# Turning 128-row tiles by transposing DMA transfers instead of TensorE

## The chip, the cores and the metric

The kernel runs on one core of a Trainium2 chip. The metric is the device time of one execution in microseconds (us). Before the change it is 1288.11 us, the median of 3 runs (1287.96 to 1288.36).

## The reference, cut to what matters

A feature matrix x of 1250 nodes by 1024 passes through four residual layers: a graph convolution, a mixture of eight experts with the best two per node, a two-layer graph network, and a gated network with quantised weights. Each begins with a row-wise layer norm. The change touches the first layer and the beginning of the second:

```python
x = x + _L0_gnn_ref(_layernorm(x), edge_index, W, b)
#   h = einsum('nd,od->no', layernorm(x), W) + b ; out = segment_sum(norm * h[col], row)
x = x + _L0_ffn_ref(_layernorm(x)[None], gate_w, w1, b1, w2, b2)[0]
#   logits = einsum('bsd,ed->bse', layernorm(x), gate_w); the two largest choose the experts
```

In both, the normed rows meet a matrix over their 1024 features. TensorE contracts over the partition, and the rows lie with nodes on the partitions, so each tile of 128 nodes must be turned: features onto partitions.

## The kernel before, in words

The 1250 nodes are NT = 10 tiles of 128. Every fp32 value is split into two fp16 parts, high and low, so a tile to be turned is 128 partitions by 2 x 1024 fp16 values, 512 KB. The program of each engine is written out by hand, in the order in which the engine runs it, with semaphores between engines; no planner moves anything. Function `front` holds all that the change touches.

Stage one runs over tiles t = 0 to 9. VectorE (DVE) writes one-hot matrices of edges (`edge`, lines 747 and 748), and TensorE (PE) multiplies them into counts of edges (`count`, line 542). A tile has four fixed rounds u = 0 to 3 and a data-dependent number of further turns before the fourth: here short tiles have one further turn, long tiles two. All further turns share one buffer: DVE may write it again only when PE has read it. In round u of tile t, PE also does a quarter of the products of the tile before, `linear(t - 1)` (line 578), and some small transposes of the counts (`flips`, lines 556 and 559). In round 1 (round 2 for tile 0) it does `turn(t)`: 16 transposes of 128x128 (line 535) of the normed tile `n16` into two PSUM banks, which ScalarE (ACT) copies into `xT` in `put` (line 422). Before it ACT norms the tile (lines 412 and 417) and DVE takes the low part (`split`, line 720). `xT` has two places; `n16` has one.

Stage two is the graph sum and the choice of experts. For n = 0 to 9 and h = 0, 1 PE makes `product(n, h)` (line 623, 20 matmuls from n = 3 on); DVE adds it to x (`arrive`, lines 906 to 911); GpSimd (POOL) makes the root; ACT norms (`norm_row`, lines 486 and 489); DVE takes the low part (`row_lo`, line 916). PE then turns tile j by `turn_hi` and `turn_lo` (lines 632 and 641, 8 transposes each), ACT and DVE copy the two halves out into `feat` (`feature_hi` line 495, `feature_lo` line 922), and PE makes `logits(j)` (lines 653 and 654), a half product or more later. DVE chooses the experts (`choose`), PE ranks them (`ranks`, line 664), DVE computes the places (`settle`), and POOL scatters the normed rows to the buffer `xs` in DRAM (`send`, line 383). The turns of tiles 0 to 8 stand in PE's program after products (3,1), (4,0), (4,1), (5,0), (5,1), (6,1), (7,1), (8,1) and (9,1); that of tile 9 stands after the last product. The expert stage begins by loading rows from `xs`, when the last scatter has landed.

SyncE (SP) issues the loads. Its order is: edges, x tiles 0 to 4, weights and bias; then three transfers of 3.5 MB each that fill `xs` with zeros (line 298); then the x tiles 5 to 9, each once its place in X is free, and tiles 0 to 4 again (line 284); in stage two a store of each normed tile to `rows` (line 327).

Of the kernel before, what the change touches and what calls it, by code (L numbers as in the profile page):

```python
# [26 lines left out]
P = 128  # L27
F32 = mybir.dt.float32
F16 = mybir.dt.float16
# [51 lines left out]
def gnn_ffn_kernel(nc, x, src, dst, l0_w, l0_b, gate, w1, b1, w2, b2, s0, n0, c0, s1, n1, c1, wg, wu, wd, dst_rows, out):  # L81
    ctx = ExitStack()
    with ctx:
# [73 lines left out]
        def front():  # L157


            with ExitStack() as c:  # L160
# [70 lines left out]
                x_ps = [ps[:, 3, :].bitcast(F16), ps[:, 4, :].bitcast(F16)]  # L231
# [12 lines left out]
                names = "flipped flip_out deg_part own_ok deg_ok dinv_ok stats moments root n32_ok hi_ok lo_ok turned x_out w_hi w_lo"  # L244
                (flipped, flip_out, deg_part, own_ok, deg_ok, dinv_ok, stats, moments, root, n32_ok, hi_ok, lo_ok, turned, x_out, w_hi,
# [9 lines left out]
                x_in = [sem(f"x_in{r}") for r in range(NT)]  # L255
                stored = [sem(f"rows_stored{s}") for s in range(MR)]
# [18 lines left out]
                def _(sp):  # L275
# [20 lines left out]
                    sp.wait_ge(blank, 1)  # L296
                    for r in range(3):
                        sp.dma_start(xs[7 * r * P:7 * (r + 1) * P, :].rearrange("(r p) d -> p r d", p=P),
                                     m32.unsqueeze(1).to_broadcast([P, 7, D])).then_inc(filled, 16)
                    for j in range(5, NT):  # L300

                        sp.wait_ge(n32_ok, j - 4)
                        rows_in(j, j - 5)
                    for j in range(5):

                        sp.wait_ge(n32_ok, j + 6)
                        rows_in(j, j)
# [17 lines left out]
                    for j in range(NT):  # L325
                        sp.wait_ge(m_lo, j + 1)
                        sp.dma_start(rows[j * P:(j + 1) * P, :], m16[j % MR][:, :, :].rearrange("p h d -> p (h d)").bitcast(F32)).then_inc(stored[j % MR], 16)
# [74 lines left out]
                def _(act):  # L402
# [4 lines left out]
                    def norm(j):  # L407
# [37 lines left out]
                    put(0)  # L445
                    for t in range(1, NT):
# [6 lines left out]
                        put(t)  # L453
# [37 lines left out]
                    def feature_hi(j):  # L491
                        act.wait_ge(m_turned, 2 * j + 1)
# [12 lines left out]
                    feature_hi(0)  # L505
                    norm_row(2)
                    expert_hi(3)
                    feature_hi(1)
                    norm_row(3)
                    feature_hi(2)  # L510
                    norm_row(4)
                    feature_hi(3)
                    odds(0)
                    feature_hi(4)
# [3 lines left out]
                    for j in range(5, NT):  # L518
                        feature_hi(j)
# [7 lines left out]
                def _(pe):  # L527
                    def turn(j):
                        pe.wait_ge(lo_ok, j + 1)
                        if j:  # L530

                            pe.wait_ge(x_out, 2 * j)
                        for h in range(2):
                            for k in range(KD):
                                mm = pe.transpose(x_ps[h][:, k * P:(k + 1) * P], n16[:, h, k * P:(k + 1) * P], ident[:, :])
                        mm.then_inc(turned, 1)

# [24 lines left out]
                    def linear(j, some):  # L562

                        for i in some:
# [10 lines left out]
                            if i == 0:  # L575
                                pe.wait_ge(x_out, 2 * j + 2)
# [17 lines left out]
                    for t in range(NT):  # L594
                        n = pe.value_load(span_i[t:t + 1, 0:1], min_val=1, max_val=CH)
                        for u in range(LEAST):
# [13 lines left out]
                            if u == (1 if t else 2):  # L610
                                turn(t)
# [1537 lines left out]
```

## Time and profile before

| | us |
|---|---|
| median of 3 runs | 1288.11 (1287.96 to 1288.36) |
| the profiled execution | 1284.92 |
| its span | 1283.2 |
| busy in the span: PE / DVE / ACT / POOL | 1196.7 / 669.2 / 427.2 / 147.6 |
| mean granted clock of TensorE | 0.977 of full speed |

The span runs from the first to the last instruction of the profiled execution, and the rows below give times from its start. An engine's busy time counts instructions in work. In a timeline row the bracket says how long the engine was idle before the instruction, and which instruction released it.

### The profile page before, as it was taken

To read this page: it belongs to the slowest core of one execution; us is meant where nothing else is said; L and a number is where in the kernel's file an instruction comes from. 1 tells how busy PE (TensorE), PEld (TensorE's weight loads), DVE (VectorE), ACT (ScalarE), POOL (GpSimd) and SP (SyncE) were. 2 spreads that over 40 slices of the span, in tenths; PEclk is the share of its full clock that TensorE was granted. 3 is DMA by queue.
4 is the path that set the end of the run, shared out by engine and by line. 5 is a ranking of instruction groups with operands and counts; after the bars stand their busy time and mean duration, and the time that the engine had idled before them with its cause. 6 is when DMAs were issued, how large, how long until landed. Compare 5 with 4: busy or idle time off the path is not lost.

```text
span 1283.2 us, 18022 instructions
## 1 busy us (share of the span) xinstructions
PE 1196.7 (93%) x7204; PEld 638.2 (50%) x7204; DVE 669.2 (52%) x1342; ACT 427.2 (33%) x547; POOL 147.6 (12%) x235
## 2 busy tenths in 40 slices
PE   3899889998699999998899999999999999999994
PEld 2455445454466666664444555555444444444441
DVE  7877775887365555555663432231334443444343
ACT  4444444544454444443554112322112011111110
POOL 3000000143000000003521000000000121112100
PEclk9999999999799999999999999999999999999996
DMA  9600113154887777665641212321122200011001
GB/s 369 263 18 30 34 33 129 50 214 181 315 293 241 237 235 238 226 217 176 210 168 43 83 48 66 116 82 34 66 99 82 99 1 33 33 50 50 33 17 45
DMA packets 53225, 159.02 MB, mean 124 GB/s; under 512 B 6122, under 2 KB 6506, under 8 KB 53136
## 3 DMA queue, kind: packets, MB, share of 16 engines
q1 hardware_dynamic: 35760, 94.17, 21.0%
q0 software_dynamic: 9024, 33.56, 7.5%
q10 hardware_dynamic: 8352, 30.09, 6.8%
q8 instruction: 59, 0.97, 0.3%
q14 instruction: 30, 0.25, 0.1%
HBM read 109.68 MB, written 48.11 MB: 123 GB/s over the span
## 4 chain that ended last, share of the span: by engine, by line
PE 68%; DVE 2%; DMA 2%; issue 1%; ACT 1%; POOL 1%; DVEq 0%; ACTq 0%; SPq 0%
PE ps_t L1834 8%; PE ps_e L1331 8%; PE ps_t L1864 8%; PE ps_t L1816 8%; PE ps_e L1316 8%; PE ps_t L1789 7%; PE ps_t L1883 7%; PE ps_t L1826 7%; PE ps_t L1903 3%; PE ps_e L1299 2%; PE ps_t L1912 1%; PE ps_t L1776 1%; DMA BIG<-results,slot_i 0%; DMA BIG<-n 0%; PE ps_t L1873 0%
## 5 line engine op out<-in xcount | busy, mean ns | idle before, releaser
L1331 PE MATMUL ps_e<-BIG 128*128 128x512 f16 (+1 forms) x576 | 128.1, 380 | 0.0
L578 PE MATMUL ps_l<-BIG 128*128 128x512 f16 x480 | 114.2, 389 | 6.3 <-DVE BIG L731 3.9
L1364 DVE SCALAR_TENSOR_TENSOR BIG<-BIG 128x1024 f16<-128x1024 f32 x68 | 82.3, 1224 | 64.7 <-ACT BIG L1185 64.0
L1789 PE MATMUL ps_t<-BIG 128*128 128x512 f16 x480 | 108.6, 388 | 6.4 <-ACT BIG L1682 6.4
L1316 PE MATMUL ps_e<-BIG 128*128 128x336 f16 (+2 forms) x864 | 111.5, 291 | 1.5 <-ACT BIG L1190 0.8
L1864 PE MATMUL ps_t<-BIG,X 128*128 128x512 f16 x480 | 105.2, 380 | 0.0
L1834 PE MATMUL ps_t<-BIG,X 128*128 128x512 f16 x480 | 103.9, 380 | 0.0
L1816 PE MATMUL ps_t<-BIG 128*128 128x512 f16 (+2 forms) x576 | 103.1, 340 | 0.0
L1316 PEld LDWEIGHTS ps_e<-BIG 128*128 128x128 f16 x864 | 79.6, 98 | 33.2 <-ACT h L1197 1.1
L623 PE MATMUL ps_l<-BIG 128*128 128x512 f16 x400 | 88.4, 379 | 0.9 <-DVE BIG L896 0.9
L1331 PEld LDWEIGHTS ps_e<-BIG 128*128 128x128 f16 (+1 forms) x576 | 59.0, 104 | 59.0
L1883 PE MATMUL ps_t<-BIG,B 128*128 128x512 f16 x400 | 88.0, 380 | 0.0
L1826 PE MATMUL ps_t<-B,X 128*128 128x512 f16 (+2 forms) x480 | 86.1, 340 | 0.0
L1185 ACT ACTIVATE BIG<-BIG 128x1024 f16<-128x1024 f32 x68 | 70.2, 1047 | 28.9 <-DVE BIG L1384 20.2
L1789 PEld LDWEIGHTS ps_t<-BIG 128*128 128x128 f16 x480 | 47.3, 100 | 63.5 <-issue 8.7
L1816 PEld LDWEIGHTS ps_t<-BIG 128*128 128x128 f16 x576 | 56.2, 98 | 45.7
L1864 PEld LDWEIGHTS ps_t<-BIG,X 128*128 128x128 f16 x480 | 47.0, 98 | 56.6
L1834 PEld LDWEIGHTS ps_t<-BIG,X 128*128 128x128 f16 x480 | 47.0, 98 | 56.3
L578 PEld LDWEIGHTS ps_l<-BIG 128*128 128x128 f16 x480 | 46.2, 100 | 56.5 <-issue 5.0
L1826 PEld LDWEIGHTS ps_t<-B,X 128*128 128x128 f16 x480 | 46.8, 98 | 38.0
L150 POOL TENSOR_SCALAR rstd<-mv 128x1 f32<-128x1 f32 x40 | 16.7, 417 | 407.7 <-DVE mv L145 342.0
L1883 PEld LDWEIGHTS ps_t<-BIG,B 128*128 128x128 f16 x400 | 38.7, 98 | 45.1
(246 smaller groups left out, 1553.7 us busy)
## 6 DMA issues: line engine op xcount, KB each, us to landing
BIG<-w SPq DMA_DIRECT2D x60, 512.0 KB, 4.4
xs<-BIG SPq DMA_DIRECT2D x3, 3584.0 KB, 31.7
X<-x SPq DMA_DIRECT2D x18, 512.0 KB, 8.1
results<-BIG ACTq DMA_DIRECT2D x16, 512.0 KB, 4.6
stage_t<-s SPq DMA_DIRECT2D x32, 256.0 KB, 3.4
g_row<-xs ACTq DMA_DIRECT2D x14, 512.0 KB, 4.5
rows<-BIG SPq DMA_DIRECT2D x10, 512.0 KB, 2.6
xres<-X ACTq DMA_DIRECT2D x10, 512.0 KB, 4.0
```

What stands on the lines that cost most here:

```text
L578: mm = pe.matmul(h_ps[:, h, :], xT[:, j % 2, a, k, :], w[:, k, b, h * HALF:(h + 1) * HALF], start=bool(first and (j or i % 3 == 0)), stop= ...
L623: return pe.matmul(sum_ps(2 * n + h), B0[:, m, n * P:(n + 1) * P], N[:, m, a, h * HALF:(h + 1) * HALF], start=(m == 0 and a == 0), stop=(m ...
L1185: act.activation(part, src, ACT.Copy, scale=WS).then_inc(w_hi, 1)
L1316: mm = pe.matmul(h_ps[m % 2][:, some], w1s[:, k, b, f * P:(f + 1) * P], xT[:, e % 2, a, k, some], start=(k == 0 and a + b == 0), stop=(k = ...
L1331: mm = pe.matmul(y_ps(m)[:, h * HALF:(h + 1) * HALF], hT[:, a, k, at:at + n], w2s[:, k, b, h * HALF:(h + 1) * HALF], start=(k == 0 and a + ...
L1364: dve.scalar_tensor_tensor(lo_, src, WS, hi_, ALU.mult, ALU.subtract).then_inc(w_lo, 1)
L1789: mm = pe.matmul(ps[:, 4 + 2 * (j % 2) + h, :], XT[:, k, a, j * P:(j + 1) * P], halves[:, h, k, b, :], start=(k == 0 and a + b == 0), stop ...
L1816: mm = pe.matmul(self_ps[:, c_:c_ + wd_], halves[:, 2 if i < 4 else 0, k, b, at], XT[:, k, a, c_:c_ + wd_], start=(k == 0 and a + b == 0), ...
L1826: mm = pe.matmul(agg_ps[:, c_:c_ + wd_], G0[:, j, a, i * P:(i + 1) * P], B1[:, j, c_:c_ + wd_], start=(j == 0 and a == 0), stop=(j == NT - ...
L1834: mm = pe.matmul(bank1(u), HT[:, j, a, k, :], halves[:, 1 + h, k, b, :], start=(k == 0 and a + b == 0), stop=(k == KD - 1 and a == 1))
L1864: mm = pe.matmul(ps[:, 2 + h, :], HT[:, n, a, k, :], halves[:, h, k, b, :], start=(k == 0 and a + b == 0), stop=(k == KD - 1 and a == 1))
L1883: mm = pe.matmul(ps[:, 4 + h, :], B1[:, m, n * P:(n + 1) * P], G1[:, m, a, h * HALF:(h + 1) * HALF], start=(m == 0 and a == 0), stop=(m == ...
```

## The change

The tiles of stage one and tiles 0 to 8 of stage two are turned by transposing DMA transfers of 512 KB from on-chip memory to on-chip memory, issued by SP, each with a semaphore of its buffer place. PE's `turn`, ACT's `put`, and for tiles 0 to 8 of stage two the PE turns and both copies are gone. Tile 9 of stage two is turned on PE as before. The three filling transfers go one each behind the transposes of tiles 2, 3 and 4.

```diff
--- SP
-                    sp.wait_ge(blank, 1)
-                    for r in range(3):
-                        sp.dma_start(xs[7 * r * P:7 * (r + 1) * P, :].rearrange("(r p) d -> p r d", p=P),
-                                     m32.unsqueeze(1).to_broadcast([P, 7, D])).then_inc(filled, 16)
-                    for j in range(5, NT):
-                        sp.wait_ge(n32_ok, j - 4)
-                        rows_in(j, j - 5)
-                    for j in range(5):
-                        sp.wait_ge(n32_ok, j + 6)
-                        rows_in(j, j)
+                    for j in range(NT):
+                        sp.wait_ge(lo_ok, j + 1)
+                        if j >= 2:
+                            sp.wait_ge(h_ok, 2 * j - 2)
+                        sp.dma_start_transpose(xT[:, j % 2, :, :, :].rearrange("p h k n -> p (h k) n"), n16.rearrange("p h d -> p (h d)")).then_inc(x_turned[j % 2], 16)
+                        if 2 <= j < 5:
+                            r = j - 2
+                            sp.wait_ge(blank, 1)
+                            sp.dma_start(xs[7 * r * P:7 * (r + 1) * P, :].rearrange("(r p) d -> p r d", p=P),
+                                         m32.unsqueeze(1).to_broadcast([P, 7, D])).then_inc(filled, 16)
+                        sp.wait_ge(n32_ok, j + 1)
+                        if j + 5 < NT:
+                            rows_in(j + 5, j)
+                        else:
+                            rows_in(j - 5, j - 5)
...
                     for j in range(NT):
                         sp.wait_ge(m_lo, j + 1)
+                        if j < NT - 1:
+                            if j >= 2:
+                                sp.wait_ge(logits_ok, j - 1)
+                            sp.dma_start_transpose(feat[:, j % 2, :, :, :].rearrange("p h k n -> p (h k) n"), m16[j % MR].rearrange("p h d -> p (h d)")).then_inc(f_turned[j % 2], 16)
                         sp.dma_start(rows[j * P:(j + 1) * P, :], ...).then_inc(stored[j % MR], 16)
--- ACT: norm, put, norm_row, feature_hi
-                            act.wait_ge(turned, j)
+                            act.wait_ge(x_turned[(j - 1) % 2], 16 * ((j - 1) // 2 + 1))
...
-                    def put(j):
-                        act.wait_ge(turned, j + 1)
-                        for h in range(2):
-                            act.activation(xT[:, j % 2, h, :, :].rearrange("p k n -> p (k n)"), x_ps[h], ACT.Copy).then_inc(x_out, 1)
...
-                            act.wait_ge(m_turned, 2 * (j - MR + 1))
+                            act.wait_ge(f_turned[(j - MR) % 2], 16 * ((j - MR) // 2 + 1))
...
                     for j in range(5, NT):
-                        feature_hi(j)
+                        if j == NT - 1:
+                            feature_hi(j)
--- PE: turn, linear, logits
-                    def turn(j):
-                        pe.wait_ge(lo_ok, j + 1)
-                        if j:
-                            pe.wait_ge(x_out, 2 * j)
-                        for h in range(2):
-                            for k in range(KD):
-                                mm = pe.transpose(x_ps[h][:, k * P:(k + 1) * P], n16[:, h, k * P:(k + 1) * P], ident[:, :])
-                        mm.then_inc(turned, 1)
...
-                                pe.wait_ge(x_out, 2 * j + 2)
+                                pe.wait_ge(x_turned[j % 2], 16 * (j // 2 + 1))
...
-                            if u == (1 if t else 2):
-                                turn(t)
...
-                        pe.wait_ge(f_hi, j + 1)
-                        pe.wait_ge(f_lo, j + 1)
+                        if j < NT - 1:
+                            pe.wait_ge(f_turned[j % 2], 16 * (j // 2 + 1))
+                        else:
+                            pe.wait_ge(f_hi, 1)
+                            pe.wait_ge(f_lo, 1)
...
-                            if (n, h) >= (3, 1) and (n < 6 or h):
-                                j = {(3, 1): 0, (4, 0): 1, (4, 1): 2, (5, 0): 3}.get((n, h), n - 1)
-                                turn_hi(j)
-                                turn_lo(j)
--- DVE: the calls feature_lo(0) to feature_lo(8) are gone, feature_lo(9) stays
```

## Rows read from the trace of the kernel before

**Rows 1.** The page's second part: busy tenths in 40 equal slices, PE alone.
```profile
PE   3899889998699999998899999999999999999994
```
**Rows 2.** The chain that ended last, in order of time: start, length, what.
```profile
325.04 3.49 DMA xs<-BIG,place_i
328.79 3.20 DMA g_row<-xs
332.04 4.73 PE ps_e L1299 x48
```
**Rows 3.** Busy time of each engine by stretches; last: PE clock, DMA share, GB/s.
```profile
20.00:40.00 20.00, 16.97 (x105) 9.46 (x106) 18.30 (x51) 14.28 (x15) 1.87 (x3) 0.91 1.02 416
320.00:340.00 20.00, 8.14 (x85) 6.84 (x86) 6.00 (x31) 3.79 (x7) 3.34 (x4) 0.58 0.82 305
```
**Rows 4.** Groups of instructions by line and form, from 0 to 400 us.
```profile
L535 PE MATMUL ps_l<-ident,BIG 128*128 128x128 f16 x160 | 11.4, 229 | 0.2
L422 ACT ACTIVATE BIG<-ps_l 128x1024 f16<-128x1024 f16 x20 | 19.3, 1018 | 2.0 <-PE ps_l L535 2.0
```
**Rows 5.** Timeline of a short tile (t = 4): start, length, engine, line, bracket.
```profile
92.04 0.26 DVE L747 TENSOR_SCALAR X<-BIG,edges 128x128 f16<-128x128 f16 x1 [1.31 <-issue]
96.59 1.23 DVE L720 TENSOR_TENSOR BIG<-BIG 128x1024 f16<-128x1024 f32 x1 [0.42 <-ACT BIG L417]
99.44 1.06 PE L535 MATMUL ps_l<-ident,BIG 128*128 128x128 f16 x16
100.33 2.75 PE L578 MATMUL ps_l<-BIG 128*128 128x512 f16 x12
107.78 0.26 DVE L747 TENSOR_SCALAR X<-BIG,edges 128x128 f16<-128x128 f16 x1 [1.30 <-issue]
108.03 2.32 PE L578 MATMUL ps_l<-BIG 128*128 128x512 f16 x10
```
**Rows 6.** Timeline of a long tile (t = 6).
```profile
127.73 2.75 PE L578 MATMUL ps_l<-BIG 128*128 128x512 f16 x12
143.99 0.26 DVE L747 TENSOR_SCALAR more_hot<-BIG,edges 128x128 f16<-128x128 f16 x1 [4.07 <-PE ps_l L542]
148.40 2.75 PE L578 MATMUL ps_l<-BIG 128*128 128x512 f16 x12
```
**Rows 7.** Timeline where tile 2 begins.
```profile
53.66 4.27 PE L578 MATMUL ps_l<-BIG 128*128 128x512 f16 x12 [3.92 <-DVE BIG L731]
```
**Rows 8.** Timeline of stage two, n = 7 (row_lo and turn of tile 6).
```profile
288.37 1.21 DVE L916 TENSOR_TENSOR BIG<-BIG 128x1024 f16<-128x1024 f32 x1
291.41 0.61 PE L632 MATMUL ps_l<-ident,BIG 128*128 128x128 f16 x8
292.36 4.48 PE L623 MATMUL ps_l<-BIG 128*128 128x512 f16 x20
296.67 0.17 PE L653 MATMUL ps_l<-gate,BIG 128*128 128x16 f16 x1
```
**Rows 9.** Timeline of stage two: row_lo and logits of tile 0.
```profile
247.35 1.18 DVE L916 TENSOR_TENSOR BIG<-BIG 128x1024 f16<-128x1024 f32 x1
254.98 0.17 PE L653 MATMUL ps_l<-gate,BIG 128*128 128x16 f16 x1
```
**Rows 10.** Timeline of stage two: row_lo and logits of tile 8, row_lo of tile 9.
```profile
308.32 1.21 DVE L916 TENSOR_TENSOR BIG<-BIG 128x1024 f16<-128x1024 f32 x1
313.95 0.17 PE L653 MATMUL ps_l<-gate,BIG 128*128 128x16 f16 x1 [1.50 <-ACT BIG L495]
317.09 1.22 DVE L916 TENSOR_TENSOR BIG<-BIG 128x1024 f16<-128x1024 f32 x1 [0.93 <-ACT BIG L489]
```
**Rows 11.** The page's DMA issues: what, queue, count, KB each, median us to landing; one timeline row of SP.
```profile
xs<-BIG SPq DMA_DIRECT2D x3, 3584.0 KB, 31.7
rows<-BIG SPq DMA_DIRECT2D x10, 512.0 KB, 2.6
...
309.56 0.32 SPq L327 DMA_DIRECT2D rows<-BIG  x1
```

More of the change, by code:

```diff
@@ L230, in front @@
                 cnt = flat[:, 0:4 * LOW]
-                x_ps = [ps[:, 3, :].bitcast(F16), ps[:, 4, :].bitcast(F16)]
                 h_ps = ps[:, 5:7, :]
@@ L243, in front @@
                 (e_in, b_in, x_pad, consts, edges_f, member_ok, there_ok, picked, span_ok, hot_ok, hot_used, more, more_used, cnt_free, cm_in, numbers, rows_ok, raw_ok, split_ok) = (sem(n) for n in names.split())
-                names = "flipped flip_out deg_part own_ok deg_ok dinv_ok stats moments root n32_ok hi_ok lo_ok turned x_out w_hi w_lo"
-                (flipped, flip_out, deg_part, own_ok, deg_ok, dinv_ok, stats, moments, root, n32_ok, hi_ok, lo_ok, turned, x_out, w_hi,
+                names = "flipped flip_out deg_part own_ok deg_ok dinv_ok stats moments root n32_ok hi_ok lo_ok w_hi w_lo"
+                (flipped, flip_out, deg_part, own_ok, deg_ok, dinv_ok, stats, moments, root, n32_ok, hi_ok, lo_ok, w_hi,
                  w_lo) = (sem(n) for n in names.split())
@@ L255, in front @@
                 x_in = [sem(f"x_in{r}") for r in range(NT)]
+                x_turned = [sem(f"x_turned{r}") for r in range(2)]
+                f_turned = [sem(f"f_turned{r}") for r in range(2)]
                 stored = [sem(f"rows_stored{s}") for s in range(MR)]
@@ L444, in _ @@
                         weight_hi(k)
-                    put(0)
                     for t in range(1, NT):
@@ L452, in _ @@
                         flip_back(t - 1, 1)
-                        put(t)
                         flip_back(t - 1, 2)
@@ L491, in feature_hi @@
                     def feature_hi(j):
-                        act.wait_ge(m_turned, 2 * j + 1)
+                        act.wait_ge(m_turned, 1)
                         if j >= 2:
@@ L504, in _ @@
                     norm_row(1)
-                    feature_hi(0)
                     norm_row(2)
                     expert_hi(3)
-                    feature_hi(1)
                     norm_row(3)
-                    feature_hi(2)
                     norm_row(4)
-                    feature_hi(3)
                     odds(0)
-                    feature_hi(4)
                     odds(1)
@@ L627, in turn_hi @@
                         pe.wait_ge(m_hi, j + 1)
-                        if j:
-                            pe.wait_ge(f_hi, j)
                         for k in range(KD):
@@ L636, in turn_lo @@
                         pe.wait_ge(m_lo, j + 1)
-                        if j:
-                            pe.wait_ge(f_lo, j)
                         for k in range(KD):
@@ L918, in feature_lo @@
                     def feature_lo(j):
-                        dve.wait_ge(m_turned, 2 * j + 2)
+                        dve.wait_ge(m_turned, 2)
                         if j >= 2:
@@ L973, in _ @@
                     arrive(3, 1)
-                    feature_lo(0)
                     row_lo(1)
@@ L977, in _ @@
                     arrive(4, 0)
-                    feature_lo(1)
                     choose(0)
@@ L981, in _ @@
                     arrive(4, 1)
-                    feature_lo(2)
                     choose(1)
@@ L985, in _ @@
                     arrive(5, 0)
-                    feature_lo(3)
                     row_lo(4)
@@ L990, in _ @@
                     arrive(5, 1)
-                    feature_lo(4)
                     choose(3)
@@ L1000, in _ @@
                         arrive(n, 1)
-                        feature_lo(n - 1)
                         settle(n - 2)
```

## The prediction

> **What bounds the kernel now.** I read the page's slices first: PE is busy for nine tenths or more nearly everywhere, with dents in the first 90 us and at 320 to 350 us [rows 1]. The chain of waits comes second: its last 950 us are PE work of the expert and later stages, and that work starts when the last scatter has landed and its rows are loaded, at 332.04 us [rows 2]. Nothing of the change lies behind that point, so whatever it does is an earlier or later start of the expert stage, carried through one to one. Third, the stretches: from 20 to 40 us DVE is busy 18.3 of 20 us and the DMA share is full; from 320 to 340 us PE is busy 8.1 us [rows 3]. So three pieces in front of 332 us have to be read on the timeline: stage one, stage two with PE full, and the tail between the last product and the last scatter.
>
> Stage one, short tiles. In tile 4 PE has no bracket, that is no idle time; the turn takes from 99.44 to 100.33, which is 0.89 us for 16 transposes [rows 5]. The 1.06 us of its row, and the 229 ns of one in the groups [rows 4], are longer only because ends overlap the next start. The tile's period is 107.78 - 92.04 = 15.74 us [rows 5]. Long tiles: DVE stands 4.07 us until PE has read the shared buffer, then fills it again, and PE waits for that; the turn lies ahead of this point on PE, so it delays the loop too. The period is 148.40 - 127.73 = 20.67 us [rows 6]. Before 53.66 us it is DVE that ends every wait; PE idles 3.92 us there for DVE's line 731 [rows 7].
>
> **Part one: the turns of stage one go.** Ten blocks of 16 transposes [rows 4]. Those of tiles 0 and 1 lie before 53.66 us, where PE has 3.92 us to spare: worth nothing [rows 7]. The other eight lie in PE's own loop: 8 x 0.89 = 7.1 us. What is late next in a short tile is DVE: of its 15.74 us it waited 0.42 for ACT [rows 5] and a little for ACT's flips (about 0.4, from the same timeline), so its own series is 14.9 us against PE's new 15.74 - 0.89 = 14.85. Four short tiles at some 0.05 us give back 0.2. Sum: 6.9 us, between 3.5 (if DVE holds every second tile) and 7.1. ACT loses 20 copies of 1018 ns [rows 4]; it bounds nothing in this stage but the 0.42 us named, so I count none of them.
>
> **Part two: the transposed tile must be there.** In tile 4 the low part is done at 96.59 + 1.23 = 97.82 and `linear(4)` starts at 108.03; with PE 0.89 earlier the transfer, from the semaphore to its landing, may take 9.3 us [rows 5]. In long tiles it is three to four more, by the same timeline. While the transfer is shorter than 9.3 us, the cost is nothing.
>
> **Part three: the turns of stage two go.** One block lasts from 291.41 to 292.36 less 0.06 for the rank products: 0.89 us again [rows 8]. Nine blocks go, but the ninth (tile 8) stands behind the last product, where it hides behind the norm of tile 9. The other eight are in PE's unbroken series: 7.1 us. DVE also loses 0.65 us a tile and POOL nothing; both had waits to spare.
>
> **Part four: the logits wait for the transfer.** There are three kinds of place. Call X the time from the low part's end to the landing. (a) Tile 0: low part done at 247.35 + 1.18 = 248.53, logits at 254.98, which move up by two blocks to 253.20: X may be 4.7 us [rows 9]. (b) Tiles 5 to 7: 288.37 + 1.21 = 289.58, logits at 296.67 - 0.89 = 295.78: X may be 6.2 us, and these three are a loop, since the next low part waits for PE's product: each excess is paid three times [rows 8]. (c) Tile 8: low part done at 309.53, logits at 313.95; behind them on DVE stand `choose(8)` and then the low part of tile 9, which waited 0.93 us for ACT anyway. So X may be 313.95 + 0.93 - 309.53 = 5.35 us [rows 10]. Behind a late `logits` on PE stands the next product, and everybody follows. The cost is (X - 4.7) + 3(X - 6.2) + (X - 5.35), each only where positive, and from 9.3 us also 4(X - 9.3) for the short tiles.
>
> **What X is.** No row shows an on-chip transposing transfer. The nearest is the plain store of the very same 512 KB by the same queue, 2.6 us; SP takes 0.32 us to issue it [rows 11]. That is the lower bound; nothing speaks for a transposed one being faster. The upper bound: if SP had to push the 16 blocks of 128x128 one after another with a full landing each, 16 x 2.6 = 42 us, which would cost (by the sum above, plus 29 us for each of the four long tiles) some 430 us. Between, I take twice the plain one, 5.3 us: the writes are cut into short pieces, and the issue takes longer, but both overlap. The row of the plain store is nearest in size, queue and buffer. Cost at 5.3: 0.6 us at tile 0, nothing else.
>
> Here the Trainium skill speaks with two voices. "Advanced Engine Details and Errata", section X-Bar Transpose (TRN2), says that such transfers are as fast as regular ones, some 350 to 400 GB/s; by that X would be the 2.6 us of the row, and the sum 0.6 us better. "VectorE: DVE Perf Modes", section The three transpose paths, gives 1309 ns for one 128x128 block by DMA against 390 ns on TensorE, and the rules below it advise TensorE where PSUM will do; 16 blocks in a row would be an estimated 21 us, with the same formula some 140 us slower than before; that is the far side of the slow rival below. On PE the trace has 0.89 us for 16 blocks in a stream, far below either.
>
> **Part five: the fill.** Three transfers of 3.5 MB leave the stretch 10 to 50 us, where DMA moves 416 GB/s [rows 3], so one takes 3670 KB / 416 = 8.8 us (its 31.7 us median is a landing behind another [rows 11]). Only x tile 5 stood behind them, needed past 90 us: no gain. Each now goes out behind transposes 2, 3, 4; the next transpose comes 15 us or more later, when the fill is through. If it weren't, a short tile would lose up to 8.8 + 5.3 - 9.3 = 4.8 us, twice: 9.6. The scatters wait for the fill only past 240 us. SP's other duties, the x tiles, have a whole tile of slack. I take nothing, and 0 to 10 us as bounds.
>
> **Sum.** 6.9 + 7.1 - 0.6 = 13.4 us. The profiled execution, 1284.92 us, would be 1271.5; the median of the runs lies 3.2 us above the profiled one, so I predict 1274.7.
>
> **Rivals.**
> The one on the other side: the transposing transfer takes over 8.5 us. There the cost reaches 3.8 + 6.9 + 3.2 = 13.9, the gain of 14.0; beyond, each microsecond costs five, and nine past 9.3. At 12 us it is 7.3 + 17.4 + 6.7 + 10.8 = 42, less 14: 28 us slower, 1316. For it: no row shows a transfer of short pieces at full speed. Against: 16 DMA engines share it.
> Issue block by block: SP spends 0.32 us on each of 16 blocks, the last landing 2.6 us later, X = 7.7 [rows 11]. Cost 3.0 + 4.5 + 2.4 = 9.9, leaving 4.1: 1284. For it: the instruction is one, but its 16 groups of 128 columns are 16 patterns. Against: nothing but the even simpler plain case.
> DVE is the bound of stage one: it loses half of part one, 1278. For it: its series is within 0.1 us of PE's. Against: half its waits vanish with it.
> The fill collides, as priced: 1284.
>
> That the turns cost PE nothing today is excluded: its series in [rows 5, 8] has no gap ahead of or behind them.
>
> **How the numbers follow.** Forecast 0.47; slow transfer 0.31; block by block 0.14; DVE 0.05; fill 0.03. What a measurement of this kernel tells from no change is 0.2%, 2.6 us. Block by block lies just past that bound, so a third of it goes to same. Faster 0.63, same 0.06, slower 0.31. The forecast's own range is X from 2.6 to 6.5: 1273 to 1280. The range that holds 8 in 10 must reach into the slow transfer: at 13 us the sum is 8.3 + 20.4 + 7.7 + 14.8 - 14 = 37, so 1325 at the top; the bottom is 1272.
>
> **What would show it.** Step by step in the profile after: no rows of line 535 and periods of 14.9 and 19.8 us for short and long tiles; `linear` without a wait for a DMA; the time from the end of line 720 or 916 to the landing, which is X; PE's wait ahead of the logits of tiles 0, 5 to 7 and 8; DMA share after transposes 2 to 4; the last scatter near 311.7 us instead of 325.04. I am wrong if X is above 6.2 us, or if DVE's brackets vanish in long tiles too.

## The result and the profile after

| | before | after | forecast |
|---|---|---|---|
| median of 20 runs each, us | 1287.97 | 1282.39 | 1274.7 |
| ratio after to before | | 0.9962, 95% interval 0.9951 to 0.9974 | 0.990 |
| gain, us | | 4.9 (3.3 to 6.3) | 13.4 |
| profiled execution, us | 1284.92 | 1280.43 | 1271.5 |
| first product of stage two, us | 214.35 | 210.36 | |
| end of its last product, us | 311.53 | 307.28 | |
| first work of the experts, us | 332.04 | 327.95 | |

The change is faster, by about a third of what was forecast. The sign was right, the size was not: the time lies inside the wide range, which reached that far up because of the slow rivals, and above the forecast's own range of 1273 to 1280. (The medians stand 5.6 us apart; the ratio compares runs taken side by side and makes it 4.9, and that is used here.) Stage one gave 4.0 us in the profile where 6.9 stood in the sum. Stage two runs from 210.36 to 307.28, which is 96.9 us, against 97.2 before: 0.3 us where 6.5 were forecast.

The page of the changed kernel, part two (busy tenths of PE and of the DMA engines in 40 slices), part three (two DMA queues; q0 is GpSimd's, with the scatters) and two of its DMA issues:

```profile
PE   3788899987799999998899999999999999999994
...
DMA  7365324398887777665641212321132200011001
...
q1 hardware_dynamic: 75280, 104.13, 26.2%
q0 software_dynamic: 9024, 33.56, 7.7%
...
xs<-BIG SPq DMA_DIRECT2D x3, 3584.0 KB, 13.0
...
rows<-BIG SPq DMA_DIRECT2D x10, 512.0 KB, 5.1
```

The ninth and tenth slices of PE (about 256 to 320 us) show 8 and 7, where before they showed 9 and 8 [rows 1]: PE has less to do there and isn't done sooner. The median store of 512 KB now needs 5.1 us to land instead of 2.6 [rows 11], though that store was not touched: something holds the engines that carry it. The queue tells what. Before, q1 had 35760 packets and 21.0% of 1283.2 us. The 19 new transfers added (75280 - 35760) / 19 = 2080 packets each, and (0.262 x 1278.4 - 0.210 x 1283.2) / 19 = 3.4 us of all 16 DMA engines each. Plain bytes at the 416 GB/s of [rows 3] would take 1.3 us for the same 512 KB.

The 3.4 us is a sum of packet times, and packets on one engine can overlap. From 134 to 135 us one such transfer runs with no other packets beside it:

```profile
DMA packets 832, 0.21 MB, mean 213 GB/s; under 512 B 832, under 2 KB 832, under 8 KB 832
...
q1 hardware_dynamic: 832, 0.21, 115.3%
```

By that rate its 524 KB fill the engines for an estimated 2.5 us, twice as long as plain bytes. So its share lies between this 2.5 us, for one alone, and the 3.4 us of packet times, the average of all 19.

Now the stretch of stage two in which the transfers run. Timeline rows of the changed kernel: start, length, engine, line; in brackets the idle time before and what ended it. L337 is the transposing transfer, L394 a scatter, L638 the first matmul of a tile's logits, L611 a product, L897 the low part of tile 9. The row 284.00:286.00 has the busy time of PE, PEld, DVE, ACT and POOL in that stretch, then TensorE's granted clock, the DMA share and GB/s:

```profile
261.82 3.67 SPq L337 DMA_TRANSPOSE BIG<-BIG  x1
267.27 1.07 POOL L394 DMA_INDIRECT xs<-BIG,place_i  x1 [0.16 <-issue]
271.12 3.97 SPq L337 DMA_TRANSPOSE BIG<-BIG  x1
271.30 0.18 PE L638 MATMUL ps_l<-gate,BIG 128*128 128x16 f16 x1 [2.93 <-DMA BIG<-BIG]
282.53 0.18 PE L638 MATMUL ps_l<-gate,BIG 128*128 128x16 f16 x1 [1.93 <-DMA BIG<-BIG]
282.95 6.16 PE L611 MATMUL ps_l<-BIG 128*128 128x512 f16 x20
...
284.00:286.00 2.00, 2.00 (x6) 0.76 (x5) 0.60 (x4) 0.00 (x0) 0.00 (x0) 0.50 1.02 416
...
310.26 0.18 PE L638 MATMUL ps_l<-gate,BIG 128*128 128x16 f16 x1 [2.95 <-DMA BIG<-BIG]
312.86 1.23 DVE L897 TENSOR_TENSOR BIG<-BIG 128x1024 f16<-128x1024 f32 x1 [0.55 <-ACT BIG L493]
```

PE waits for the transfer of tile 4 (2.93 us) and of tile 5 (1.93). After the second wait a product of 20 matmuls takes 6.16 us instead of the usual 4.48 [rows 8]: from 284 to 286 us the granted clock is 0.50, the lower of its two levels (1.2 GHz). The product after the first wait runs at full speed. Together that is 2.93 + 1.93 + 1.68 = 6.5 us, which is what the forecast had left of the eight removed turns (7.1 - 0.6). The wait of 2.95 us at tile 8 costs nothing: on DVE, the low part of tile 9 still waits for ACT behind it.

Why those two tiles? Three answers on the DMA issues of the changed kernel, in the windows 248 to 252, 261 to 266 and 270.5 to 275 us (count, then us from issue to landing):

```profile
BIG<-BIG SPq DMA_TRANSPOSE x1, 5.0
...
xs<-BIG,place_i POOLq DMA_INDIRECT x1, 10.1
BIG<-BIG SPq DMA_TRANSPOSE x1, 9.4
...
BIG<-BIG SPq DMA_TRANSPOSE x1, 11.4
```

Tiles 0 to 3 land after 4.3 to 5.1 us, tiles 7 and 8 after 4.4 and 4.3. Tiles 4, 5 and 6 need 9.4, 11.4 and 9.1. The first two scatters are sent at 259 and 261 us, the next six from 267 to 277 and two more by 281. In front of tiles 7 and 8 there are two scatters each, the later one sent 2.2 us ahead of the transfer, but their packets are through before the transfer's first ones move (at 297.6 and 298.0 us for tile 7), and those two transfers are as quick as one alone.

Stage one lost part of its gain at two tile starts (L728 is DVE's first comparison of a tile, L532 PE's count):

```profile
91.17 0.25 DVE L728 TENSOR_SCALAR X<-BIG,edges 128x128 f16<-128x128 f16 x1 [2.56 <-issue]
93.00 0.81 PE L532 MATMUL ps_l<-X 128*128 128x384 f16 x6 [0.98 <-DVE X L729]
...
107.19 0.25 DVE L728 TENSOR_SCALAR X<-BIG,edges 128x128 f16<-128x128 f16 x1 [2.57 <-issue]
```

The gap at a tile start is 1.30 or 1.31 us in [rows 5]. At these two it is 2.56 and 2.57, and PE waits for DVE behind each, 0.98 and 1.21 us. Counted on PE, from one tile's first linear to the next, tile 4 lasts 16.0 us (the other wait falls in tile 5, a long one); the two late short tiles last 15.0 and 14.9, as forecast. These are the two tile starts at which the second and the third piece of the fill (issued at 81.36 and 98.28, landing 13.2 and 12.2 us later) are in flight.

One more thing differs. The long tile that starts at 126.29 us:

```profile
126.29 4.75 PE L568 MATMUL ps_l<-BIG 128*128 128x512 f16 x12
...
142.67 0.26 DVE L728 TENSOR_SCALAR more_hot<-BIG,edges 128x128 f16<-128x128 f16 x1 [3.18 <-PE ps_l L532]
...
147.09 2.75 PE L568 MATMUL ps_l<-BIG 128*128 128x512 f16 x12
```

DVE's wait of 4.07 us [rows 6] is 3.18 now; that is the 0.89 of the turn. But the tile still lasts 147.09 - 126.29 = 20.8 us, since its first 12 matmuls took 4.75 us instead of 2.75. The stretch 124 to 132 us shows a granted clock of 0.61 (0.50 from 126 to 130), the same place before shows 1.00. The forecast for this tile was 19.8.

### The profile page after: what moved, and what is told of

Its sections match the earlier page's. It is cut to its first block, busy times and chain, and to the rows that moved or that the text cites. A ratio compares the mean times of both kernels' runs of the same rounds, so it can differ in the third digit from the quotient of the medians.

```text
span 1278.4 us, 17368 instructions
## 1 busy us (share of the span) xinstructions
PE 1182.1 (92%) x6900; PEld 621.3 (49%) x6900; DVE 664.4 (52%) x1333; ACT 399.2 (31%) x518; POOL 151.2 (12%) x235
## 3 DMA queue, kind: packets, MB, share of 16 engines
q1 hardware_dynamic: 75280, 104.13, 26.2%
q0 software_dynamic: 9024, 33.56, 7.7%
## 4 chain that ended last, share of the span: by engine, by line
PE 68%; DMA 3%; DVE 2%; ACT 1%; issue 1%; POOL 1%; ACTq 0%; DVEq 0%; SPq 0%; POOLq 0%
PE ps_t L1809 8%; PE ps_e L1306 8%; PE ps_t L1839 8%; PE ps_t L1791 8%; PE ps_e L1291 8%; PE ps_t L1764 7%; PE ps_t L1858 7%; PE ps_t L1801 7%; PE ps_t L1878 3%; PE ps_e L1274 2%; PE ps_t L1887 1%; DMA BIG<-results,slot_i 1%; DMA results<-BIG 1%; PE ps_t L1751 1%; PE ps_t L1848 0%
## 5 line engine op out<-in xcount | busy, mean ns | idle before, releaser
L1764 PE MATMUL ps_t<-BIG 128*128 128x512 f16 x480 | 105.2, 379 | 6.1 <-ACT BIG L1657 6.1
L611 PE MATMUL ps_l<-BIG 128*128 128x512 f16 x400 | 89.6, 384 | 0.9 <-DVE BIG L877 0.9
L568 PEld LDWEIGHTS ps_l<-BIG 128*128 128x128 f16 x480 | 46.4, 101 | 55.2 <-issue 6.4
L611 PEld LDWEIGHTS ps_l<-BIG 128*128 128x128 f16 x400 | 38.6, 99 | 47.1 <-issue 3.7
```

The costliest lines, as they stand in the source:

```text
L568: mm = pe.matmul(h_ps[:, h, :], xT[:, j % 2, a, k, :], w[:, k, b, h * HALF:(h + 1) * HALF], start=bool(first and (j or i % 3 == 0)), stop= ...
L611: return pe.matmul(sum_ps(2 * n + h), B0[:, m, n * P:(n + 1) * P], N[:, m, a, h * HALF:(h + 1) * HALF], start=(m == 0 and a == 0), stop=(m ...
L1764: mm = pe.matmul(ps[:, 4 + 2 * (j % 2) + h, :], XT[:, k, a, j * P:(j + 1) * P], halves[:, h, k, b, :], start=(k == 0 and a + b == 0), stop ...
```

## The experiments

From here "the changed kernel" is the one above. Microseconds against the kernel before are the ratio's distance from 1, times 1287, with its 95% interval.

### e1 and e2: one stage at a time

e1 keeps the transfers of stage one only, e2 those of stage two only:

```diff
-                        if j < NT - 1:
+                        if j not in PET:        # e1: PET = (0, ..., 9), turned on TensorE as before
```
```diff
-                        sp.dma_start_transpose(xT[:, j % 2, :, :, :]..., n16...)   # e2: stage one as before,
+                            if u == (1 if t else 2):                             # with the fill at its start
+                                turn(t)
```

> Only the input tiles are turned by DMA; the feature tiles go through TensorE as before. Theory A (the gain is stage one's alone; in stage two the transfers take back what TensorE saves): 4 to 5 us under the kernel before, so equal to the changed kernel within 1 us; stage two starts near 210.4, its products take 97.0 us as before, no wait of PE on a DMA there. Theory B (each stage gives about half of the 4.9 us): 2 to 3 us under the kernel before.

> Only the feature tiles are turned by DMA; stage one and the blank fill stand as before. Theory A: 0 to 0.6 us under the kernel before; logits 4 and 5 wait 2 to 3 us each on the transfer, as in the changed kernel. Theory B: 2 to 3 us under it. Theory C (what makes the transfers of tiles 4 and 5 slow comes in from stage one, by its queue or its fill): X falls to 5.3 us, the waits go, and the kernel gains 5 to 6 us.

Measured: e1 -5.5 us (-7.9 to -3.2), e2 +0.4 us (-1.7 to +2.4). In e1 stage two starts at 210.79 and its products take 97.2 us. In e2 they take 95.6, and logits 4 wait as in the changed kernel, here with the slow product (granted clock 0.51) right behind; logits 5, which were expected to wait too, have no wait left a slow product later:

```profile
279.79 0.18 PE L652 MATMUL ps_l<-gate,BIG 128*128 128x16 f16 x1 [3.81 <-DMA BIG<-BIG]
...
280.27 6.03 PE L625 MATMUL ps_l<-BIG 128*128 128x512 f16 x20
```

Theory A holds: the two add up to the whole (-5.1 against -4.9), and the gain is stage one's. Theory C falls: without the transfers of stage one and with the fill long gone, the transfer of tile 4 takes 10.3 us and that of tile 5 11.5. What slows them is in stage two.

### e5 and e6: what slows the transfer

```diff
-                            pool.indirect_dma_start(xs[:, :], ..., m16[j % MR]..., None).then_inc(sent[j % MR], 16)
```
```diff
-                        sp.dma_start(rows[j * P:(j + 1) * P, :], m16[j % MR]...).then_inc(stored[j % MR], 16)
```

> The changed kernel without the indirect scatters of the normed rows into xs in stage two (nothing else waits for them then; the experts read the blank rows). Theory S (a transfer of 4.3 to 5.1 us becomes one of 9 to 11 us where GpSimd's scatters share the 16 DMA engines with it): X is 4.3 to 5.5 us for all nine tiles, no wait of TensorE ahead of logits 4 and 5, and the products of stage two take 91 to 92.5 us from first to last instead of 96.9. Theory Q (SyncE's own queue is full: a transfer of 3.4 us of all engines and a store of 1.2 us each 4 us): X of tiles 4 and 5 stays above 8 us and the products take over 95 us.

> The changed kernel without the stores of the normed rows to the tensor rows in stage two (19 MB-scale traffic stays in xs; later stages read whatever rows holds). Theory S: X of tiles 4 and 5 still 8 to 10 us, waits of 1 to 4 us ahead of their logits, the products 95 to 97 us. Theory Q: X falls to 4.3 to 5.5 us for every tile, no such wait, the products 91 to 92.5 us.

("19 MB-scale" in the second text is a slip: the ten stores carry 5 MB.) Measured: e5 -15.3 us (-19.0 to -11.7) and e6 -8.9 us (-11.8 to -5.8) against the kernel before. Some of e5's and e6's time comes from work left out elsewhere, so the products are the fairer measure: 90.3 us in e5, 93.5 in e6, 96.9 in the changed kernel, 97.2 before. The transfers of e5, windows 261 to 266 (tile 4) and 271 to 276 (tile 5), and its stretch 262 to 284 us (PE, PEld, DVE, ACT and POOL busy; clock, DMA share, GB/s):

```profile
BIG<-BIG SPq DMA_TRANSPOSE x1, 6.1
...
BIG<-BIG SPq DMA_TRANSPOSE x1, 4.5
...
262.00:284.00 22.00, 22.00 (x153) 10.77 (x152) 17.54 (x73) 6.16 (x13) 2.01 (x6) 1.00 0.56 131
```

The same stretch of the changed kernel:

```profile
262.00:284.00 22.00, 17.14 (x127) 8.15 (x126) 15.67 (x68) 6.16 (x13) 11.63 (x15) 1.00 1.07 266
```

PE is full in the one and stands 4.86 us in the other, and the DMA share falls from full to 0.56. In e6, without the stores but with the scatters, tile 4 still needs 9.8 us and tile 6 6.0:

```profile
BIG<-BIG SPq DMA_TRANSPOSE x1, 9.8
...
BIG<-BIG SPq DMA_TRANSPOSE x1, 6.0
...
271.58 0.18 PE L634 MATMUL ps_l<-gate,BIG 128*128 128x16 f16 x1 [3.06 <-DMA BIG<-BIG]
```

Theory S stands for tile 4, with a size off: without the scatters its transfer takes 6.1 us, where at most 5.5 was expected, and without the stores 9.8. So the scatters beside it, and not SyncE's own queue, are the larger part. For tile 5 both count: its wait goes when either is left out. So do they for tile 6, with 9.1 us in the changed kernel, 6.0 without the stores and 4.7 without the scatters. The 93.5 us of e6 fit neither theory's range (95 to 97 and 91 to 92.5). They are the 90.3 of e5 and one wait of 3.06, and no slow product followed that wait. Without waits the products take 97.2 - 90.3 = 6.9 us less, so the eight turns are worth what they were said to be.

### e10: the scatters moved apart

```diff
-                        if j == 5:
-                            for late in range(1, 4):
-                                send(late)
-                        if j >= 6:
-                            send(j - 2)
+                        if j == 6:
+                            send(1)
+                        if j >= 7:
+                            send(2 * j - 12)
+                            send(2 * j - 11)
```

(with the fine fill of e7, below)

> The kernel of e7 (all but the last tile by DMA, fine fill) with the scatters of tiles 1 to 3 no longer in one burst behind the moments of tile 5, but tile 1 behind those of tile 6, then two tiles each behind 7, 8 and 9. Theory S: the transfer of tile 5 meets no burst, so its wait of 4.5 us and the slow products behind it (3 us) go, the one ahead of logits 4 (the scatters of tile 0 stay where they were) stays at 2 to 3 us, the products take 94 to 97 us instead of 101.5, and the kernel is 3 to 6 us under e7, less up to 1 us for scatters that end later. Rival (X grows from the transfers' own backlog): waits and time as in e7.

Measured: -3.9 us (-5.9 to -1.8) against the kernel before, where e7 had -6.6. Landing of the transfers in e10: tile 5 (window 268 to 273), tile 6 (281 to 286), tile 7 (291 to 296), tile 8 (300 to 305):

```profile
BIG<-BIG SPq DMA_TRANSPOSE x1, 4.6
...
BIG<-BIG SPq DMA_TRANSPOSE x1, 5.0
...
BIG<-BIG SPq DMA_TRANSPOSE x1, 8.3
...
BIG<-BIG SPq DMA_TRANSPOSE x1, 11.4
...
310.42 0.20 PE L637 MATMUL ps_l<-gate,BIG 128*128 128x16 f16 x1 [7.25 <-DMA BIG<-BIG]
...
312.43 1.22 DVE L896 TENSOR_TENSOR BIG<-BIG 128x1024 f16<-128x1024 f32 x1
```

The landing times do what theory S says, tile by tile: tiles 5 and 6, now without scatters beside them, land in 4.6 and 5.0 us (15.0 and 9.3 in e7), and tiles 7 and 8, which got the scatters, need 8.3 and 11.4. The products take 96.7 us, as expected. The time does not follow: the expected 3 to 6 us under e7 did not come. (The medians put e10 2.7 us over e7, the two profiles 0.8 us under it, and the intervals overlap, so no difference is shown either way.) I gave the moved scatters 1 us, but the wait they make has only changed its place. At tile 8 it is 7.25 us, more than the norm of tile 9 can hide: the low part of tile 9 starts 312.43 - 303.15 = 9.3 us behind the last product's end, in the changed kernel 312.86 - 307.28 = 5.6. The 3.7 us between them go into the chain that ends stage two, against the 4.8 us that the products won (101.5 - 96.7).

### e3, e7 and e9: the place and the size of the fill

```diff
-                        if 2 <= j < 5:
-                            r = j - 2
+                        if 0 <= j < 3:          # e3
+                            r = j - 0
```
```diff
-                        if 2 <= j < 5:
-                            r = j - 2
+                        if 1 <= j < 8:          # e7, e8, e9, e10, e11: pieces of 3 blocks
                             sp.wait_ge(blank, 1)
-                            sp.dma_start(xs[7 * r * P:7 * (r + 1) * P, :]..., m32...[P, 7, D])
+                            sp.dma_start(xs[3 * (j - 1) * P:3 * j * P, :]..., m32...[P, 3, D])
```

> The changed kernel with the three pieces of the blank fill behind transposes 0, 1 and 2 instead of 2, 3 and 4. Theory F (VectorE's tile starts of 2.56 us instead of 1.30 come from a piece of the fill in flight then): the gaps at the starts of tiles 4 and 5 fall to 1.30, PE's waits of 0.98 and 1.21 there go, both short tiles last 14.9 to 15.1 us instead of 16.0, and the kernel is 2.0 to 2.5 us under the changed one; should a piece be in flight at another tile start, the gap grows there. Rival (the gap belongs to those two tiles, whatever the DMA does): gaps of 2.56 stay and the time is the changed kernel's.

Measured: -3.9 us (-6.0 to -1.8), the changed kernel's time. The gaps in e3:

```profile
52.99 0.26 DVE L728 TENSOR_SCALAR X<-BIG,edges 128x128 f16<-128x128 f16 x1 [2.88 <-issue]
55.33 4.40 PE L568 MATMUL ps_l<-BIG 128*128 128x512 f16 x12 [5.49 <-DVE BIG L712]
...
92.37 0.25 DVE L728 TENSOR_SCALAR X<-BIG,edges 128x128 f16<-128x128 f16 x1 [1.31 <-PE ps_l L532]
...
107.23 0.25 DVE L728 TENSOR_SCALAR X<-BIG,edges 128x128 f16<-128x128 f16 x1 [1.30 <-PE ps_l L532]
```

The gaps at the starts of tiles 4 and 5 are 1.31 and 1.30 again: tile 4 lasts 14.9 us, theory F's mechanism holds, and the rival's (the gap belongs to the tiles) falls. But the long gap has moved to 52.99 with the fill, in front of a place where PE waits for DVE anyhow (5.49 us against 3.92 in [rows 7]), so stage two starts at 210.40 all the same. Tile 1's start, with the first piece in flight, has a gap of 1.41 us too where the changed kernel has 0.19. The expected 2.0 to 2.5 us did not come: the fill now stands where it costs about as much.

> The changed kernel with the blank fill in seven pieces of 1.5 MB behind transposes 1 to 7 instead of three of 3.5 MB behind 2 to 4; a piece should last some 5.6 us and be over before the next tile start. Theory F (a piece in flight at a tile start doubles VectorE's gap there and costs 1.1 us): gaps 1.30 at all later tile starts, short tiles of 14.9 to 15.1 us, first product of stage two near 208.2 instead of 210.4, 2 to 2.5 us under the changed kernel, so 7 to 8 us under the kernel before. Rival: the fill costs by its bytes wherever it stands, and the time is the changed kernel's within 0.5 us.

> The kernel of e1 (input tiles by DMA, all feature tiles on TensorE) with the fine fill of e7. It takes stage two's waits out of the comparison. Theory F: stage two starts near 207.5 instead of 210.8, its products take 97.2 us, and the kernel is 2.5 to 3.3 us under e1, so 8.0 to 8.8 us under the kernel before. Rival (what the fine fill won at stage two's start in e7 was lost to the fill's bytes, not to stage two's waits): within 1 us of e1.

Measured: e7 -6.6 us (-8.4 to -4.6), e9 -7.9 us (-10.7 to -4.9). In both the starts of tiles 4 and 5 have the short gap, here e7:

```profile
89.96 0.25 DVE L727 TENSOR_SCALAR X<-BIG,edges 128x128 f16<-128x128 f16 x1 [1.31 <-PE ps_l L531]
...
283.63 0.20 PE L637 MATMUL ps_l<-gate,BIG 128*128 128x16 f16 x1 [4.54 <-DMA BIG<-BIG]
284.08 6.75 PE L610 MATMUL ps_l<-BIG 128*128 128x512 f16 x20
```

Stage two starts at 207.53 in e7 and at 207.85 in e9, where the five kernels with the coarse fill behind transfers 2 to 4 or 0 to 2 and no idle turns had 210.3 to 210.8; all five kernels with the fine fill have 206.4 to 207.9. e9 is 2.4 us under e1 by the medians' ratios (the intervals of the two overlap; stage two starts 2.9 us earlier in its profile). The 1.7 us that e7 is under the changed kernel lie between the two theories, and the intervals overlap here as well. Its profile gave part back in stage two: it starts its products earlier, tile 5's transfer meets the burst more squarely (15.0 us), and its products take 101.5 us. That is one execution, and the runs of e7 spread over 5.9 us. The piece in front of the row 89.96 landed at 89.3 us, so it was in flight in the first half of this gap (88.7 to 90.0) and did not lengthen it: what is slow needs something in flight later in the gap.

### e8: the two late tiles back on TensorE

```diff
+PET = (4, 5, 9)          # these feature tiles are turned on TensorE, the others by DMA
```

> As the kernel with the fine fill, and feature tiles 4 and 5 are turned on TensorE again, as in the kernel before; tiles 0 to 3 and 6 to 8 by DMA. Theory S: the waits of 2.9 and 1.9 us ahead of logits 4 and 5 go for 2 times 0.89 us of turns, so stage two's products take 92.5 to 94 us instead of 96.9 and the kernel is 3 to 4 us under the one with the fine fill, 10 to 12 us under the kernel before. Rival (another transfer is late in their place, or the clock takes it back): within 1 us of the one with the fine fill.

Measured: -14.2 us (-17.0 to -11.3) against the kernel before, median 1272.66 us, the fastest of all kernels here that compute the whole result. The products take 91.9 us; the expected 92.5 to 94 was a little high, and the step from e7 is 7.6 us rather than 3 to 4, since e7 lost more than its two waits of 2.62 and 4.54 us. Its last stretch, and the landings of its tiles 3 (window 253 to 258) and 6 (278 to 283):

```profile
BIG<-BIG SPq DMA_TRANSPOSE x2, 5.1
...
BIG<-BIG SPq DMA_TRANSPOSE x1, 4.4
...
302.80 0.20 PE L655 MATMUL ps_l<-gate,BIG 128*128 128x16 f16 x1 [3.35 <-DMA BIG<-BIG]
...
305.00 1.22 DVE L919 TENSOR_TENSOR BIG<-BIG 128x1024 f16<-128x1024 f32 x1
```

Two turns of 0.89 us buy the absence of two waits and a slow product, worth 6.5 us in the changed kernel. Six of the eight turns stay off PE: 97.2 - 91.9 = 5.3 us, and 6 x 0.89 = 5.3.

### e4 and e11: TensorE's clock

```diff
+                    def idle_turn():
+                        for h in range(2):
+                            for k in range(KD):
+                                pe.transpose(x_ps[h][:, k * P:(k + 1) * P], ident[:, :], ident[:, :])
...
+                            if u == (1 if t else 2):    # e4: in every tile, at the old place of the turn
+                                idle_turn()
...
                             if u == LEAST - 1:          # e11, on top of e8: ahead of the last count
...
+                                if t in (2, 5, 6, 7):
+                                    idle_turn()
```

> The changed kernel with 16 TensorE transposes of the identity put back in each tile of stage one where the turn used to stand; nothing reads them. Theory K (in the long tiles the turn's time is given back because TensorE falls to its lower clock after its waits): with the idle turns the linear behind the waits is back at 2.75 us for 12 matmuls (4.75 now), so the long tiles stay at 20.7 to 20.9 us although 0.89 us of work came back; the whole stage loses 1.5 to 3.5 us against the changed kernel. Rival (the clock does not follow from this work): the linear still takes 4.75, long tiles grow to 21.6, and the kernel loses 5 to 6 us.

> The kernel of e8 with 16 TensorE transposes of the identity, read by nobody, in the long tiles 2, 5, 6 and 7, ahead of the last count, where TensorE waits 0.9 us for VectorE anyway. Theory K2 (the low clock of the linear behind that wait comes from TensorE standing idle in it): no linear of 12 takes over 3 us behind those waits, up to 2 us less in each tile that had one, and the kernel is 1 to 2 us under e8. Rival (the idle turns only cost what of them doesn't fit the wait; the clock falls now and then anyway): the time of e8, or up to 1 us more.

Measured: e4 +0.9 us (-1.0 to +2.8), so 5.8 us over the changed kernel. That is the rival's number, and the trace agrees: a linear at the lower clock is there with the turns in place:

```profile
149.68 4.66 PE L574 MATMUL ps_l<-BIG 128*128 128x512 f16 x12
```

e2, whose stage one is that of the kernel before to the letter, has one as well:

```profile
129.45 4.64 PE L580 MATMUL ps_l<-BIG 128*128 128x512 f16 x12
```

Its stage two starts at 217.97, where the profile of before says 214.35: two executions of the same stage one, 3.6 us apart. So a dear linear like that at 126.29 us needs no part of the change. It comes in some executions after PE's waits for DVE in the long tiles and not in others, and the medians average over it. e11 ended at -13.0 us (-16.1 to -10.0), e8's time within what can be told, and not the 1 to 2 us under it that theory K2 expected. With the waits partly filled, the linears behind them took 2.75, 3.15, 3.34 and 2.75 us, two of them over the 3 us of K2, but some of the idle turns were themselves slow (1.47 us for 16). Whether anything here can hold the clock up is left open.

## Why the prediction was wrong, point by point

**What bounds the kernel.** This held. Everything behind the first expert work moved one to one: from there to the end the spans take 951.2 us before and 950.5 after, and so the forecast could be made in front of 332 us.

**Part one, the turns of stage one (6.9 us forecast).** The size is right within the noise: e9, which has this part with nothing in its way, gains 7.9 us (4.9 to 10.7), 1.2 of them from the earlier beginning named below, and e4 shows the price of the same work from the other side (5.8 us; 7.1 less the 0.98 and 1.21 us that PE waits for DVE in two tiles anyway is 4.9). The period of 14.9 us came where no fill was in flight. In long tiles the 0.89 us showed in DVE's wait, as said. The prediction left out that stage one would begin earlier. With the fill gone from there, DVE's start of tile 1 had a gap of 0.19 us instead of 1.41, and its start of tile 2 came at 50.16 us instead of 51.33. The first linear came at 27.59 us instead of 29.41. From the first linear of tile 2 to stage two the four kernels with the fine fill and no idle turns take 154.0 to 155.4 us, the kernel before 160.7, and e2, whose stage one is the same, 164.2. So one profile pair says 5.3 and another 10.2, and the forecast of 6.9 lies between. The forecast period of 19.8 us for long tiles was not quite met: tiles 6 and 7 last 19.9 to 20.8 us in the kernels with neither turns nor idle turns, 20.7 and 20.8 in the profile of before, 22.2 and 21.7 in e2. In the tile at 126.29 us it is the slow stretch shown above.

**Part two.** Right for tiles 1 to 9, whose linears wait for no DMA in any run. The first linear, that of tile 0, starts at 27.59 us, just as its transfer lands (23.09 + 4.4), and in e4 it waits 0.50 us for it. The prediction gave no bound for this tile; it cost nothing, since DVE ends the waits there.

**Part three, the turns of stage two (7.1 us).** Right as a term: e5 gives 6.9 us.

**Part four, the logits' waits (0.6 us): the step that failed.** The sum had one term for each place, from one X. A transfer with nobody beside it lands in 4.3 us (I took 5.3 with the low part's end as its start), so tile 0 paid nothing, and block by block (7.7) and the slow rival are both excluded as properties of the transfer. The error was to treat X as one number for all tiles. In the changed kernel it is 4.3 to 5.1 us without a burst of scatters and 9.1 to 11.4 us beside it, and which tiles have scatters beside them stood in the program: tile 0's behind the moments of tile 4, three tiles' in one burst behind those of tile 5. The sum named the places that could pay as tiles 0, 5 to 7 and 8. It was tiles 4 and 5, with 2.93 and 1.93 us: I gave no threshold for tile 4 at all, although its transfer may take only 271.30 - 2.93 - 261.8 = 6.6 us (row above), about as much as that of the tiles I named. And I saw the danger in the loop of the late tiles. There tile 7's transfer ran alone, and tile 6's, at 9.1 us over the 6.2 allowed, still landed 0.8 us ahead of its logits (293.31 us), which the slow product had put off. The sum also had no term for what follows a wait: the product behind tile 5's took 1.68 us more at the lower clock. The three together are the 6.5 us. Whether a wait is followed by the lower clock differs from one to the next (after 3.06 us in e6 it was not), and why stays open.

The prediction bounded the landing time only. The other price of a transfer is its share of the 16 engines, and I took it as that of the plain store, silently. It is 2.5 to 3.4 us a tile, beside a store of 1.3 and two scatters of 1.5 each (q0: 7.7% of 1278.4 us for 33.56 MB): together 6.8 to 7.7 us of all the engines. In the changed kernel the low parts of tiles 0 to 4 follow each other in 2.6 to 6.7 us, so the engines fall behind there.

Here the pages of the Trainium skill can be weighed against this case. "Advanced Engine Details and Errata", section X-Bar Transpose (TRN2), puts such transfers at the speed of regular ones, 350 to 400 GB/s. This case's trace disagrees: a transfer alone moves 213 GB/s, half of what plain bytes reach (416), in 2080 packets of some 250 bytes. "VectorE: DVE Perf Modes", section The three transpose paths, has 1309 ns for one block by DMA; here the 16 blocks of a tile landed in 4.3 us where 16 such blocks would make an estimated 21. The same page's advice in section Rules for kernel authors, TensorE where PSUM will do, is what e8 follows for the two tiles that have company.

**Part five, the fill (nothing, bounds 0 to 10 us).** Inside its bounds, but not nothing: 2.4 us by e9 against e1, and the 1.2 us that its leaving gave at the beginning. A piece took 12.2 to 13.2 us and not 8.8, still less than the 15 to the next transfer. The prediction looked at who waits for the queue. What the fill slowed was DVE's start of a tile, which waits for no queue of the program: 2.56 us instead of 1.30.

**The tail.** The last scatter went out at 320.82 us rather than near 311.7 us, which is 4.2 us earlier than before and not 13.4. The chain behind it is unchanged, the experts' first work 327.95 - 307.28 = 20.7 us behind the last product, 20.5 before:

```profile
320.82 3.54 DMA xs<-BIG,place_i
...
324.63 3.27 DMA g_row<-xs
...
327.95 2.10 PE ps_e L1274 x18
```

**The rivals.** None of them was what happened, though the one on the other side named the right quantity (X over 8.5 us) at the wrong tiles. The fill's rival, a late transfer in stage one, had the wrong cause: no transfer was late there. The range held the time only because it reached up to that rival. The forecast's own range did not: it had no term for what the new stream and the scatters do to each other, nor for the clock after a wait.

## What to carry to other kernels

A transfer has two prices: the time until it lands, and its share of the DMA engines. Before work goes from an engine to DMA, write down for the stretch what all queues ask of the 16 engines, with the transfer's own share (here 2.5 to 3.4 us for 512 KB, at least twice its bytes' worth), and look which of the tiles have other traffic beside them; those land later. Then it need not be all or nothing: of nine tiles, moving seven and leaving two gave 14.2 us (e8), where moving all nine with the same fill gave 6.6 (e7). Moving the other traffic away (e10) only moved the wait to the tiles that got it.

And a slow run of matmuls in one execution is one draw: the same code showed stage two starting 3.6 us apart.

## What the hardware showed that was not expected

- An on-chip transposing transfer of 512 KB (128 x 2048 elements of 2 bytes, 16 blocks) lands 4.3 us after its issue, occupies SP for 1.3 to 6.4 us (0.32 for a plain store [rows 11]), and goes in 2080 packets, at 213 GB/s when alone (packet times of 3.4 us of all 16 engines, as an average of 19).
- Beside a burst of scatters it lands after 8.3 to 15.0 us, and a plain 512 KB store in the same stretch of the changed kernel after 6.8 and 11.0 us instead of 2.6. Two scatters whose packets are through before its own begin do not delay it (4.3 and 4.4 us, tiles 7 and 8).
- With a 3.5 MB piece of the fill in flight, DVE's start of a loop over the tile's edges takes 2.5 to 2.9 us instead of 1.3 (and 1.41 instead of 0.19 at tile 1). What is slow in that gap was not settled. In the gap before 107.19 us only packets of the queue q1 are seen and none of instructions. The kernel before had 1.31 us at 51.33 us, where its fill was just ending.
- After waits of 2.0 and 0.9 us TensorE sometimes runs its next 12 matmuls of 512 columns in 4.6 to 4.75 us instead of 2.75 (granted clock 0.50 from 126 to 130 us in the changed kernel, the lower of its two levels, 1.2 and 2.4 GHz), with real turns, idle turns or none in the tile. The same clock of 0.50 stands in the slow product of stage two.
